# Taking one or two gathers a block out of GpSimd's queue: 128 or 192 edges a block copied by ScalarE and VectorE from a turned table

**Trace summary.** One profiled execution on the slowest core, in us unless ns is written; L12 is line 12 of the kernel. 1 busy time (PEld: TensorE's weight loads), 2 busy tenths in 40 slices (PEclk: granted clock), 3 DMA queues, 4 the chain that ended last, 5 costly groups with the idle time before them and its releaser, 6 DMA issues. The chain is left out here.

```text
span 16753.7 us, 144683 instructions
## 1 busy us (share of the span) xinstructions
PE 6564.9 (39%) x36852; PEld 5710.0 (34%) x36852; DVE 6802.5 (41%) x7639; ACT 2370.5 (14%) x4095; POOL 12358.2 (74%) x13058
## 2 busy tenths in 40 slices
PE   4666666665333333333311111111113333343434
PEld 4566556664222222222211111111113333333333
DVE  5555555554333333333321111111125666666665
ACT  1111111111111111111100000000002222222222
POOL 6777777776677777777777777777777777777775
PEclk7766677666666666666655555555556666666666
DMA  3333333332344444444322222222225555555552
GB/s 98 97 97 97 97 97 97 97 97 64 83 106 106 106 106 106 106 106 106 87 58 66 66 66 66 66 66 66 66 56 135 145 145 145 145 145 145 145 145 84
DMA packets 2538218, 1664.67 MB, mean 99 GB/s; under 512 B 1744493, under 2 KB 2045976, under 8 KB 2538054
## 3 DMA queue, kind: packets, MB, share of 16 engines
q1 hardware_dynamic: 1666054, 616.14, 15.0%
q0 software_dynamic: 417408, 431.46, 14.6%
q10 hardware_dynamic: 454720, 616.68, 10.3%
HBM read 919.51 MB, written 743.50 MB: 99 GB/s over the span
## 5 line engine op out<-in xcount | busy, mean ns | idle before, releaser
L307 POOL DMA_INDIRECT e_g<-table,e_idx x9408 | 8876.2, 943 | 2937.1 <-issue 2840.7
L307 POOL DMA_INDIRECT e_g<-table,e_sd x3136 | 2962.5, 945 | 1037.7 <-issue 939.3
L825 PE MATMUL e_zT<-ident,e_g 128*128 128x128 f32 x3136 | 900.2, 384 | 2541.3 <-DMA e_g<-table,e_idx 2541.3
L328 DVE TENSOR_TENSOR_SCAN e_R<-e_same,e_R,e_gT 128x512 f32<-128x512 bf16 x392 | 501.8, 1280 | 3420.7 <-PE e_gT L738 3400.2
L535 DVE TENSOR_TENSOR e_hot_low<-e_numbers,e_low 128x1024 bf16<-128x1024 f32 x784 | 956.6, 1220 | 1749.3 <-PE e_cnt L441 1731.5
L738 PE MATMUL e_gT<-ident,e_g 128*128 128x128 f32 x1568 | 385.9, 428 | 3220.8 <-DMA e_g<-table,e_idx 3220.8
L825 PEld LDWEIGHTS e_zT<-ident,e_g 128*128 128x128 f32 x3136 | 735.4, 289 | 2578.5 <-DMA e_g<-table,e_idx 2347.5
L684 DVE TENSOR_TENSOR_SCAN e_R<-e_reset,e_R,e_zW 128x512 f32<-128x512 bf16 x392 | 501.7, 1280 | 2650.3 <-PE e_zW L641 2623.1
L738 PEld LDWEIGHTS e_gT<-ident,e_g 128*128 128x128 f32 x1568 | 307.5, 224 | 3292.1 <-DMA e_g<-table,e_idx 3292.1
L460 PE MATMUL e_zT<-e_eaT,e_wpad 80*128 80x128 f32 x6272 | 1411.1, 369 | 0.0
L959 ACT COPY e_o<-e_oT 128x512 f32<-128x512 f32 x784 | 458.6, 586 | 6684.2 <-PE e_oT L950 6681.7
(11 more groups left out here) (233 smaller groups left out, 10482.2 us busy)
## 6 DMA issues: line engine op xcount, KB each, us to landing
stream<-e_o ACTq DMA_DIRECT2D x1176, 256.0 KB, 3.7
e_same<-same_d SPq DMA_DIRECT2D x1568, 128.0 KB, 3.2
stream<-e_o ACTq DMA_DIRECT2D x392, 512.0 KB
e_g<-table,e_idx POOLq DMA_INDIRECT x9408, 2.5
own_at_start<-e_zero SPq DMA_DIRECT2D x196, 512.0 KB
e_own<-own_at_start SPq DMA_DIRECT2D x784, 128.0 KB
e_eh<-in_edge_attr SPq DMA_DIRECT2D x784, 128.0 KB
maxes<-e_max ACTq DMA_DIRECT2D x196, 512.0 KB
```

The source lines that it names most:

```text
L307: nc.gpsimd.indirect_dma_start(g[:, j * P + half * F:j * P + (half + 1) * F], None, table, IND(ap=idx[:, half * T + j:half * T + j + 1], a ...
L825: nc.tensor.matmul(in_order(zT[q])[:, jj, :], g[par][:, j * P:(j + 1) * P], ident[:], start=True, stop=False)
```

**Timings so far.**

| what | us |
|---|---|
| median of 3 runs | 16754.94 (16754.51 to 16755.88) |
| the profiled execution, its own time | 16755.38 |
| its span in the trace | 16753.7 |
| GpSimd busy | 12358.2 (74%) |
| VectorE busy | 6802.5 (41%) |
| TensorE matmul busy | 6564.9 (39%) |
| ScalarE busy | 2370.5 (14%) |

**Task.**

```python
h = relu(layernorm(x)); x = x + L0(h)   # relu(h[src] + edge_attr_10 @ W + b), segment_sum over dst, MLP, batch norm
h = relu(layernorm(x)); x = x + L1(h)   # relu([h[dst], h[src] - h[dst]] @ W1 + b1) @ W2 + b2, segment_max over dst
h = relu(layernorm(x)); x = x + L2(h)   # (h @ W.T + b) * out_deg**-0.5, rows of src, segment_sum over dst, in_deg**-0.5
h = relu(layernorm(x)); x = x + L3(h)   # m = relu(h[src] + edge_attr_64); softmax over dst per feature; MLP, batch norm
```

**Change tried.** The table of a layer is also kept turned in SBUF, as `columns` (64 features x 12,500 nodes, float32, 50,000 bytes a partition): `setup` and the node stages turn it chunk by chunk with TensorE and ScalarE. The last 128 edges of a half block are its tail. In a block of parity p, `COPIED[layer][p]` of the two tails are no longer gathered. Their names (four times the node plus an offset, int32) are loaded by SyncE one block ahead; ScalarE and VectorE load each into a register and copy 4 bytes a partition out of `columns` into `picked`, ScalarE the first `BY_ACT[layer][p]` of them. TensorE adds `picked` with one more matmul. The products that don't need the gathered rows are moved ahead of the wait for them in layers 0 and 3. SyncE issues the stores that ScalarE issued. The scratch for the dynamic DMAs is halved.

```diff
+TAIL = P
+FIRST = 32896
+COPIED = {0: (1, 1), 1: (1, 2), 2: (1, 2), 3: (1, 1)}
+BY_ACT = {0: (88, 88), 1: (80, 144), 2: (64, 128), 3: (92, 92)}
...
+        wide = sb("wide", [P, N])
+        columns = wide[0:F, :]
+        column_bytes = columns.bitcast(U8)
...
+                        nc.vector.tensor_scalar(w_place[:], w_src[:], 4.0, float(FIRST), ALU.mult, ALU.add).then_inc(s_place, 1)
...
+                        for c in range(NC):
+                            act.wait_ge(s_turned, c + 1)
+                            for a in range(2):
+                                nc.scalar.copy(column_view(c, a), turned_view(pT[c % 2], a)).then_inc(s_drawn, 1)
...
+        def load_names(sp, names, b, s, copied):
+
+            for half in range(copied):
+                sp.dma_start(names[:, half * TAIL:(half + 1) * TAIL],
+                             where_d[bass.ds(b[half], BK)][BK - TAIL:BK].rearrange("(o e) -> o e", o=1)).then_inc(s, 16)
+
+        def gather(g, table, idx, s, copied):
             for j in range(T):
                 for half in range(2):
...
+                    if j < T - 1 or half >= copied:
+                        nc.gpsimd.indirect_dma_start(
+                            g[:, j * P + half * F:j * P + (half + 1) * F], None, table,
+                            IND(ap=idx[:, half * T + j:half * T + j + 1], axis=0)).then_inc(s, 16)
...
+        def pick(engine, copy, picked, names, lo, hi):
+
+            to = picked[:].bitcast(U8)
+            for k in range(lo, hi, 32):
+                _, places = nc.values_load_multi_w_load_instructions(
+                    names[0:1, k:min(k + 32, hi)], engines=(engine,), min_val=FIRST, max_val=FIRST + 4 * (N - 1),
+                    skip_runtime_bounds_check_because="they are four times the number of a node, plus FIRST")
+                for i, place in enumerate(places):
+                    half, e = divmod(k + i, TAIL)
+                    last = copy(to[half * F:(half + 1) * F, 4 * e:4 * e + 4], column_bytes[:, bass.ds(place - FIRST, 4)])
+            return last
+
+        def pick_act(picked, names, layer, par):
+
+            return pick(mybir.EngineType.Activation, nc.scalar.copy, picked, names, 0, BY_ACT[layer][par])
+
+        def pick_dve(picked, names, layer, par):
+
+            return pick(mybir.EngineType.DVE, same_values, picked, names, BY_ACT[layer][par], COPIED[layer][par] * TAIL)
...
+        def turn_tail(out, g, picked, copied, start):
+
+            if copied == 1:
+                nc.tensor.matmul(out, g[:, (T - 1) * P:T * P], ident[:], start=start, stop=False, skip_group_check=True)
+            return nc.tensor.matmul(out, ident[:], picked[:], start=start and copied == 2, stop=True, skip_group_check=True)
...
                         def load(it, par):
                             rows = block_rows(sp, 2 * it + par)
-                            wait_reuse(sp, gathered[par], it * GOT)
+                            wait_reuse(sp, picked_act[par], it)
+                            wait_reuse(sp, picked_dve[par], it)
                             sp.sem_inc(loading, 1)
-                            load_rows(sp, idx[par], src, rows, idx_in[par], 1)
+                            load_names(sp, names[par], rows, names_in[par], COP[par])
+                            wait_reuse(sp, gathered[par], it * GOT[par])
+                            sp.sem_inc(loading, 1)
+                            load_tailed(sp, idx[par], src, rows, idx_in[par], COP[par])
...
+                        def store(it, par):
+                            for q in range(Q):
+                                sp.wait_ge(o_copied[q][par], it + 1)
+                            sp.sem_inc(storing, 1)
+                            store_rows(sp, o[par], stream, 2 * it + par, stored[par], F)
+                        two_ahead(sp, load, store)
...
+                            for jj in range(3):
+                                nc.tensor.transpose(tail_order(gT[1])[:, jj, :], g[par][:, (4 + jj) * P:(5 + jj) * P], ident[:])
+                            pe.wait_ge(picked_act[par], it + 1)
+                            pe.wait_ge(picked_dve[par], it + 1)
+                            turn_tail(gT[1][:, HALF - TAIL:HALF], g[par], picked[par], COP[par], True
+                                      ).then_inc(g_turned[1][par], 1)
...
+                        def copies(it, par):
+                            act.wait_ge(names_in[par], 16 * COP[par] * (it + 1))
+                            wait_reuse(act, g_turned[Q - 1][par], it)
+                            act.sem_inc(act_picks, 1)
+                            pick_act(picked[par], names[par], 2, par).then_inc(picked_act[par], 1)
+
                         def give(it, par):
-                            give_back(act, it, par, o[par], stream, oT, o_turned, o_copied, stored)
-                        rounds(act, give)
...
+                            give_back(act, it, par, o[par], oT, o_turned, o_copied, stored)
+                        staggered(act, copies, give)
...
-                        rounds(dve, scan)
+                        staggered(dve, copies, scan)
```

More of the change, by code:

```diff
@@ L152, in gnn_kernel @@
         eps = sb("eps", [P, 1])
[L155 to L249, removed]
@@ new lines, in setup, with each, over_features, _ @@
+        def setup():
+            with Stage() as ctx:
+                W = E // P
+                d_cur = sb("d_cur", [P, W + 1], I32, ctx)
+                m_same = sb("m_same", [P, W], BF16, ctx)
+                m_reset = sb("m_reset", [P, W], BF16, ctx)
+                mean = sb("mean", [NP, NT], F32, ctx)
+                var = sb("var", [NP, NT], F32, ctx)
+                rstd = sb("rstd", [NP, NT], F32, ctx)
+                sq = sb("sq", [NP, NT, F], F32, ctx)
+                w_src = sb("w_src", [P, W], I32, ctx)
+                w_place = sb("w_place", [P, W], I32, ctx)
+                pT = [ps(f"setup_pT{i}", [P, 8, P], ctx) for i in range(2)]
+                s_src, s_place, s_placed, s_turned, s_drawn = (ctx.sem(f"setup_{n}") for n in (
+                    "src", "place", "placed", "turned", "drawn"))
+                s_dst, s_first, s_dve, s_sq, s_std, s_out, s_const = (
+                    ctx.sem(n) for n in ("setup_dst", "setup_first", "setup_dve", "setup_squares", "setup_std", "setup_out",
+                                         "setup_const"))
+                s_x = [ctx.sem(f"setup_x{k}") for k in range(PARTS)]
+                parts = [slice(k * NT // PARTS, (k + 1) * NT // PARTS) for k in range(PARTS)]
+                def each(name):
+                    return [f"{name}{k}" for k in range(PARTS)]
+                SD = steps("eps", *each("mean"), "mean_s", *each("centred"), "same", "reset", *each("var"), "var_s", "rstd",
+                           *each("h"))
+                def over_features(t, part):
+                    return t[:, part].unsqueeze(2).to_broadcast([NP, NT // PARTS, F])
+                with nc.Block() as block:
+                    @block.sync
+                    def _(sp):
+                        for k, part in enumerate(parts):
+                            sp.dma_start(X[:, part, :], node_view(x)[:, part, :]).then_inc(s_x[k], 16)
+                        sp.dma_start(w_src[:], src.rearrange("(p i) -> p i", p=P)).then_inc(s_src, 16)
+                        dv = dst.rearrange("(p i) -> p i", p=P)
+                        sp.dma_start(d_cur[:, 1:W + 1], dv).then_inc(s_dst, 16)
+                        sp.dma_start(d_cur[1:P, 0:1], dv[0:P - 1, W - 1:W], allow_slow_non_contiguous=True).then_inc(s_dst, 16)
+                        sp.wait_ge(s_dve, SD["same"])
+                        sp.dma_start(same_d.rearrange("(p i) -> p i", p=P), m_same[:]).then_inc(s_out, 16)
+                        sp.wait_ge(s_dve, SD["reset"])
+                        sp.dma_start(reset_d.rearrange("(p i) -> p i", p=P), m_reset[:]).then_inc(s_out, 16)
+                        for k, part in enumerate(parts):
+                            sp.wait_ge(s_dve, SD[f"h{k}"])
+                            sp.dma_start(node_view(table0)[:, part, :], HN[:, part, :]).then_inc(s_out, 16)
+                        sp.wait_ge(s_place, 1)
+                        sp.dma_start(where_d.rearrange("(p i) -> p i", p=P), w_place[:]).then_inc(s_placed, 16)
+                        sp.wait_ge(s_out, 16 * (2 + PARTS))
+                        sp.wait_ge(s_placed, 16)
+                    @block.gpsimd
+                    def _(pool):
+                        nc.gpsimd.memset(d_cur[0:1, 0:1], -1).then_inc(s_first, 1)
+                        nc.gpsimd.memset(ident[:], 0.0).then_inc(s_const, 1)
+                        nc.gpsimd.memset(halves[:], 0.0).then_inc(s_const, 1)
+                        nc.gpsimd.memset(before[:], 1.0).then_inc(s_const, 1)
+                        nc.gpsimd.iota(iota[:], pattern=[[1, P]], base=0, channel_multiplier=0,
+                                       allow_small_or_imprecise_dtypes=True).then_inc(s_const, 1)
```

(187 more changed lines are left out.)

232 lines of the change are left out of this document (154 added, 78 removed).

**Forecast.** The prediction took GpSimd's queue of gathers to bound the four edge stages: 16,755 less 1235 for removed gathers, plus 60 for turning the tables and 50 for overshoot, gave about 15,630 us, range 15,500 to 16,100.

**After the run.** The kernel now needs 15.7% more time.

The changed kernel takes 19,377.87 us (median of 4 runs, 19,372.95 to 19,384.73), the kernel before 16,755.39 us: a ratio of 1.1566, 95% interval 1.1545 to 1.1586. It is slower, and outside the stated range.

A forecast was written before the change was run, and what follows sets the result against it.

The forecast's parts named there:

- 980 gathers: Edge stages: one gather fewer per block in layers 0 and 3, one or two in layers 1 and 2, saving 1235 us.
- A small copy: ScalarE in the edge stages: a copy should cost near 0.12 us, about 0.1 us of its 216 ns hidden behind its neighbour.
- the prediction's sum: ScalarE's work per block, 15.7 us in layer 1, 17.0 in layer 3, leaving 15 to 20 ns a copy for address loading.
- as forecast: Layer 2's edge stage: the period of a block was to become about 18.2 us, from about 20 us.
- The whole forecast: Whole kernel: about 15,630 us after the change, from 16,755 us.
- both fit: Layers 1 and 3: ScalarE's 15.7 and 17.0 us a block fit within periods of about 18.2 and 18.9 us.
- Stores leave ScalarE's queue, which was waiting anyway.: Edge stages: the stores move off ScalarE's queue, which was said to be waiting anyway; no size was given.
- The rival that I named: Edge stages: nothing overlaps, copies cost 216 ns, ScalarE sets periods of 21.9 to 26.4 us; 19,900 us; slower given 0.14.

**Why the prediction was wrong.**

**The main cause.** The copies and the loads of their names were put at places in ScalarE's, VectorE's and SyncE's queues where other work has to wait for them. Layers 0, 1 and 3 became rings, in which each engine waits for the one before, and did not run at GpSimd's pace of 1.25 us a gather. With the same copies in another order, and nothing left out, the kernel took 15,557 us and not 19,378, and GpSimd's waits for its indices fell from 4,141 us to 185. The 3,821 us between the two kernels split by the time of a block: layer 0 from 28.9 to 18.7 us, 2000 us; layer 3 from 23.9 to 18.7 us, 1020 us; layer 1 from 22.3 to 18.1 us, 820 us.

**What held.** The change removes 980 gathers at 1.26 us, about 1,235 us, and the others keep their 943 ns. A small copy was put at 0.12 us, by the overlap of neighbouring evictions in the trace before; 32 took 3.14 us, 98 ns each. ScalarE's waits before its batches of copies, in which the addresses are loaded, came to 38 ns a copy on average in the kernel with the better order, so that a copy cost up to 0.14 us in all, just what the prediction's sum had room for. The Trainium skill, "Perfetto Trace Analysis", section "Optimizing Scalar/DVE Operations", gives about 93 ns for ScalarE and 60 ns for VectorE as the overhead of an operation on SBUF and says that the profiled time is about twice that. The trace agrees for ScalarE, 98 ns a copy with 189 ns shown; VectorE's took 73 ns a copy with 182 ns shown, two and a half times as much. Layer 2, with 96 copies on either engine, came out at 18.1 us, as forecast. The whole forecast, 15,630 us, is within 0.5% of what the change gives in the better order.

**The step that failed: "both fit".** I added up ScalarE's work in a block of layers 1 and 3, found 15.7 and 17.0 us under GpSimd's 18.2 and 18.9 us a block, and took GpSimd's time as the result. A sum says that an engine can keep up, not that it will: it leaves out when the copies may start and who waits behind them. Layer 0, where ScalarE has the fewest copies and about 14 us of work, became the slowest at 28.9 us. VectorE's share was not added up at all; it fits as well, for in the better order VectorE is busy for 80% of layer 3, its fullest, and the layer keeps GpSimd's pace.

**Layer 0.** ScalarE's queue holds 11 us of copies for block b + 2 ahead of a 0.36 us eviction for block b + 1, on which 7.2 us of TensorE's products hang. With the eviction first, and that alone, the layer fell from 28.9 to 18.7 us and the kernel from 19,378 to 17,376 us. The late names made the ring longer but were not needed for it: loading them earlier, and that alone, left the layer at 23.9 us.

**"Stores leave ScalarE's queue, which was waiting anyway."** That looked at the queue they leave and not at the one they enter. SyncE's queue runs in order too: it waits for the evictions of block b before it stores them, and the names and indices of block b + 3 stand behind. In layer 3 ScalarE stood still for 8.3 us before each block's copies. With names and indices ahead of the stores in every layer, still all on SyncE, layer 3 fell from 23.9 to 18.8 us and the kernel, by this alone, to 17,450 us. The move itself is not the fault: with the stores back on ScalarE, and the copies where they were, the kernel took 19,287 us, for then issuing the stores delays the copies. The Trainium skill, "Perfetto Trace Analysis", section "DMA Optimizations", suggests one engine for the loads and another for the stores in loops. Here that arrangement, tried with the copies at their first places only, changed the time by no more than 0.5%, while the better order of loads and stores on one engine took 10% off.

**Layer 1.** ScalarE copied for block b + 1 while VectorE's sum z of block b lay ready for its relu, 3 us in the traced block, and then both engines waited 4.5 and 6.3 us for TensorE's and VectorE's next steps. GpSimd was held up too: SyncE may load the next names only when ScalarE's copies have freed their buffer, the indices stand behind the names, and GpSimd waited 4.7 us a block for them. With the copies moved into ScalarE's and VectorE's waits, one block further ahead, SyncE no longer waited for the copies, and the layer fell to 18.1 us from the 22.5 that it took with layers 0 and 3 already mended. Which of the two engines matters more was not tried, nor the indices ahead of the names.

**The rival that I named** had about the right time (19,900 us) for a wrong reason: each copy at 216 ns, which none cost. Its 21.9, 26.4, 21.9 and 25.9 us a block miss the measured 28.9, 22.3, 18.1 and 23.9 in every layer, so the nearness of the sum is chance.

**What to carry to other kernels.**

When work moves from a busy engine to idle ones, the sum of each engine's work is only the first half of the estimate. The second is to write down each queue's order for one block, put in the moved work, and follow the chain of waits from one block's last operation to the next block's same operation; a short operation that another engine waits for belongs ahead of the long batch, and a load for a later block belongs ahead of a store that waits for this one. If after such a change no engine is near full and several show waits of the same few microseconds, look for an order before taking the work out again.

**What the runs showed of the hardware.**

Loading 32 register values for use as addresses cost ScalarE about 0.9 us between batches of 32 copies, 28 ns a value, less than the copies themselves (98 ns). Over the kernel with the better order, ScalarE's waits before its batches come to 38 ns a copy, whatever else is in them.

The issue of two stores is a row of 0.93 us on ScalarE's queue. Yet in layer 0 of the kernel that issues its stores there, ScalarE stood 4.1 to 4.3 us between eviction and copies, against 1.35 and 2.38 us in the one with SyncE's names ahead of the stores: a row of an issue is no bound on what it costs the queue.
